# Idle products in three waits, one expert step placed earlier, and setup loads moved to the next block

## The diff under test

- `stay_warm(10, 5)` after the transposes of E, before its first products.
- In D: `stay_warm(6)` before and `stay_warm(5)` after the transposes (22 before them in batch 0, as ahead of the change), and `stay_warm(3, 3)` before the first score with experts, `stay_warm(40, 3)` without. 
- `SLOTS_F` has 14 slots among the 64 tiles in place of 15, so `EARLY` goes from 3 to 4: half-step 3 and the down product of expert 0 run before the scores.
- Of the nine split weights only the six of the attentions are split in the setup block. The other three (`wqB`, `w1C`, `wD`) are split in the second block: the high parts at the start of ScalarE's list, the low parts between VectorE's low parts of queries and keys and its first maxima.
- The 17 `first_loads` go from GpSimd's queue in the setup block to SyncE's in the second, followed there by the store of A's split weights and the 11 `plain_loads`, which were in the setup block.

```diff
--- before.py
+++ after.py
@@ -217,7 +217,7 @@
         first_loads += batch_inputs(0)
         PLAIN_IN = 16 * len(plain_loads)
 
-        SLOTS_F = [TILES * k // (2 * EXP - 1) for k in range(2 * EXP - 1)]
+        SLOTS_F = [TILES * k // (2 * EXP - 2) for k in range(2 * EXP - 2)]
         EARLY = 2 * EXP + 2 - len(SLOTS_F)
         batch = [0]
 
@@ -239,6 +239,7 @@
 
             return 2 * k + half if k else 1
 
+        ATTENTION_W, OTHER_W = list(split_to)[0:6], list(split_to)[6:]
         setup = ctx.enter_context(ExitStack())
         block = setup.enter_context(nc.Block())
 
@@ -250,21 +251,15 @@
                     sp.dma_start(xT_in, a["xT"][0]).then_inc(first_x_in, 16)
             sp.wait_ge(w_lo, 3)
             sp.dma_start(w_scratch[1], kept).then_inc(kept_E, 16)
-            for dst, src in plain_loads:
-                sp.dma_start(dst, src).then_inc(plain_in, 16)
-            sp.wait_ge(w_lo, 6)
-            sp.dma_start(w_scratch[0], att_w[:].bitcast(F32)).then_inc(kept_A, 16)
 
         @block.gpsimd
         def _(pool):
             nc.gpsimd.memset(neg_half[:], -0.5).then_inc(const_ok, 1)
             nc.gpsimd.memset(euler[:], math.e).then_inc(const_ok, 1)
-            for dst, src in first_loads:
-                pool.dma_start(dst, src).then_inc(first_in, 16)
 
         @block.scalar
         def _(act):
-            for n, r in zip(split_to, raw):
+            for n, r in zip(ATTENTION_W, raw):
                 act.wait_ge(split_in[n], 16)
                 nc.scalar.mul(split_to[n][0], r, DH ** -0.5 if n in ("wqA", "wqE") else 1.0).then_inc(w_hi, 1)
 
@@ -277,7 +272,8 @@
             nc.vector.memset(ones[:], 1.0).then_inc(const_ok, 1)
             nc.vector.memset(minus_max[:], 0.0).then_inc(const_ok, 1)
             nc.vector.memset(lift[:].bitcast(F32), 0.0).then_inc(const_ok, 1)
-            for i, ((h, l), r) in enumerate(zip(split_to.values(), raw)):
+            for i, (n, r) in enumerate(zip(ATTENTION_W, raw)):
+                h, l = split_to[n]
                 dve.wait_ge(w_hi, i + 1)
                 nc.vector.scalar_tensor_tensor(out=l, in0=r, scalar=DH ** -0.5 if i in (0, 3) else 1.0, in1=h.bitcast(F32),
                                                op0=ALU.mult, op1=ALU.subtract).then_inc(w_lo, 1)
@@ -289,6 +285,14 @@
 
         begin = ctx.enter_context(ExitStack())
         block = begin.enter_context(nc.Block())
+
+        @block.sync
+        def _(sp):
+            for dst, src in first_loads:
+                sp.dma_start(dst, src).then_inc(first_in, 16)
+            sp.dma_start(w_scratch[0], att_w[:].bitcast(F32)).then_inc(kept_A, 16)
+            for dst, src in plain_loads:
+                sp.dma_start(dst, src).then_inc(plain_in, 16)
 
         @block.tensor
         def _(pe):
@@ -334,6 +338,9 @@
         @block.scalar
         def _(act):
             h = next_head
+            for n, r in zip(OTHER_W, raw[len(ATTENTION_W):]):
+                act.wait_ge(split_in[n], 16)
+                nc.scalar.copy(split_to[n][0], r).then_inc(w_hi, 1)
             for n, (dst, bank) in enumerate(((kh[0], 2), (qh[0], 3), (kh[1], 4), (qh[1], 5))):
                 act.wait_ge(h["qk_mm"], n + 1)
                 nc.scalar.copy(dst, ps[:, bank, :]).then_inc(h["qk_hi"], 1)
@@ -354,6 +361,10 @@
             for n, (dst, hi, bank) in enumerate(((kl[0], kh[0], 2), (ql[0], qh[0], 3), (kl[1], kh[1], 4), (ql[1], qh[1], 5))):
                 dve.wait_ge(h["qk_hi"], n + 1)
                 nc.vector.tensor_tensor(dst, ps[:, bank, :], hi.bitcast(F32), ALU.subtract).then_inc(h["qk_lo"], 1)
+            dve.wait_ge(w_hi, len(split_to))
+            for n, r in zip(OTHER_W, raw[len(ATTENTION_W):]):
+                h_part, l_part = split_to[n]
+                nc.vector.tensor_tensor(l_part, r, h_part.bitcast(F32), ALU.subtract).then_inc(w_lo, 1)
             for q in range(TT):
                 dve.wait_ge(h["max"], q + 1)
                 at = 6 - 2 * (q % 2)
@@ -923,7 +934,8 @@
                     up(0, 6)
                     route(F_, "rF")
                     pe.wait_ge(idx_ok, past(idx_ok) + 1)
-                transpose_x(b, 3, x0, 0 if experts else 22)
+                transpose_x(b, 3, x0, 6 if experts else 22)
+                stay_warm(5)
                 pe.wait_ge(xl_ok, past(xl_ok) + 3)
                 for i in range(3):
                     mm3(ps[:, i, :], cols(split_w["wD"], slice(P * i, P * i + P)), XT).then_inc(s["qkv"], 1)
@@ -933,6 +945,7 @@
                         up_beside(j)
                         if j >= 3 and j % 2 == 1:
                             down_beside((j - 3) // 2)
+                stay_warm(3 if experts else 40, 3)
                 pe.wait_ge(s["v"], past(s["v"]) + 1)
                 for n in range(TILES):
                     e, i = divmod(n, 4)
@@ -998,6 +1011,7 @@
                 pe.wait_ge(xn_ok, past(xn_ok) + normed(0))
                 pe.transpose(OB[:, 0:CTX], cz[0:CTX, :], ident[0:CTX, 0:CTX]).then_inc(xt_mm, 1)
                 transpose_x(b, 4, x0, 0, 5)
+                stay_warm(10, 5)
                 begin_attention(att["E"], TT + 1)
                 attention(b, "E", TT + 1, next_values)
             batch[0] = BATCH
```

## The program it belongs to

```python
x = ln(x + L0_attn(x))          # A: 16 heads of 64, softmax over 512 keys
x = ln(x + L0_xattn(x, ctx))    # B: 16 heads of 8, 77 keys
x = ln(x + L0_ffn(x))           # C: 8 gelu experts, top 2
x = ln(x + L1_attn(x))          # D: softmax of scores, of which only the diagonal weighs V
x = ln(x + L1_xattn(ctx, x))    # E: queries from x, keys from x and ctx, 16 heads of 64
x = ln(x + L1_ffn(x))           # F: 8 gated experts, top 1, and one shared
```

```python
scores = einsum('neax,nebx->neab', Q, K)
A = softmax(scores, axis=2)     # weights: diagonal of A
out = diag(A)[..., None] * V
```

## Baseline

| | us |
|---|---|
| time, median of 3 runs (lowest to highest) | 1846.21 (1844.91 to 1847.32) |
| the profiled execution's own time | 1846.8 |
| span of its trace | 1844.4 |
| busy: TensorE (PE), VectorE (DVE), ScalarE (ACT), GpSimd (POOL) | 1629.1, 1359.1, 808.5, 848.2 |
| granted TensorE clock, mean over the span | 0.951 |
| chain that ended last, shares | PE 66%, DVE 20%, ACT 5% |

### One profiled run, no edit

How to read it: one execution, slowest core, us unless ns; L and a number is a source line. 1 busy time by engine, 2 the same in 40 slices (tenths; PEclk the granted TensorE clock), 3 DMA queues, 4 the chain that set the end, 5 groups by cost and what they waited for, 6 DMA issues and landing times.

```text
span 1844.4 us, 23998 instructions
## 1 busy us (share of the span) xinstructions
PE 1629.1 (88%) x9104; PEld 966.6 (52%) x9104; DVE 1359.1 (74%) x2211; ACT 808.5 (44%) x1363; POOL 848.2 (46%) x543
## 2 busy tenths in 40 slices
PE   3998888999997877899998878899999887779988
PEld 2446636455446645544545654645554574464455
DVE  4796686786886678688696679768779567967844
ACT  3442373444542365344443437344445244724421
POOL 2564362664663334266466224346645432516640
PEclk9999957999999999899999989889999998989999
DMA  9000220001000220001000220000100022000000
GB/s 352 1 1 1 84 66 14 1 35 47 1 1 11 92 45 4 19 1 69 12 1 1 80 46 23 19 1 1 69 12 1 1 81 58 12 6 1 1 1 6
DMA packets 30554, 58.90 MB, mean 32 GB/s; under 512 B 19234, under 2 KB 24106, under 8 KB 27881
## 3 DMA queue, kind: packets, MB, share of 16 engines
q1 hardware_dynamic: 29848, 56.61, 9.1%
q0 software_dynamic: 592, 0.77, 0.2%
HBM read 45.84 MB, written 11.53 MB: 31 GB/s over the span
## 4 chain that ended last, share of the span: by engine, by line
PE 66%; DVE 20%; ACT 5%; issue 3%; DMA 1%; POOL 1%; SPq 1%; DVEq 0%; ACTq 0%
PE ps L540 63%; ACT arena L1156 2%; DVE negm L1547 2%; DVE over_sum L1326 2%; DVE minus_max L1318 2%; DVE arena L1331 1%; PE ps L654 1%; PE ps L843 1%; DVE x L1452 1%; DVE arena L1496 1%; DVE arena L1420 1%; ACT arena L1070 1%; DMA arena_r<-k_scratch 1%; DVE arena L1486 1%; DVE negm L1417 1%
## 5 line engine op out<-in xcount | busy, mean ns | idle before, releaser
L457 POOL TENSOR_TENSOR arena<-arena 128x1024 f32<-128x1024 f32 x224 | 545.1, 2433 | 503.1 <-ACT arena L1070 485.6
L540 PE MATMUL ps<-arena_r 64*128 64x512 f32 (+3 forms) x2744 | 551.0, 434 | 33.3 <-DMA arena_r<-k_scratch 23.9
L1070 ACT ACTIVATE arena<-ps 128x1024 f32<-128x1024 f32 (+1 forms) x288 | 294.8, 1023 | 366.6 <-PE ps L540 366.6
L540 PEld LDWEIGHTS ps<-arena_r 64*128 64x128 f32 (+2 forms) x2744 | 260.5, 188 | 325.1 <-issue 137.7
L1318 DVE TENSOR_REDUCE minus_max<-ps 128x2 f32<-128x1024 f32 x224 | 269.6, 1203 | 120.1 <-PE ps L540 119.9
L540 PE MATMUL ps<-arena 128*64 128x512 f32 (+1 forms) x1152 | 298.3, 615 | 0.0
L1326 DVE RECIPROCAL over_sum<-ps 128x256 f32<-128x256 f32 x128 | 221.9, 1742 | 88.4 <-PE ps L540 88.0
L1156 ACT ACTIVATE arena<-ps,negm 128x512 f32<-128x512 f32 x256 | 174.2, 703 | 93.3 <-DVE negm L1547 93.2
L1547 DVE TENSOR_REDUCE negm<-ps 128x1 f32<-128x512 f32 x256 | 165.9, 679 | 45.4 <-PE ps L540 45.4
L510 POOL TENSOR_TENSOR arena<-arena,ident 128x512 f32<-128x512 f32 x64 | 81.5, 1273 | 200.5 <-ACT arena L1156 145.9
L540 PEld LDWEIGHTS ps<-arena 128*64 128x64 f32 (+1 forms) x1152 | 65.6, 136 | 119.9 <-issue 118.7
(11 more groups left out here) (239 smaller groups left out, 2325.2 us busy)
## 6 DMA issues: line engine op xcount, KB each, us to landing
att_w<-w_scratch SPq DMA_DIRECT2D x7, 3072.0 KB, 10.4
arena_r<-q_scratch SPq DMA_DIRECT2D x16, 256.0 KB
arena_r<-k_scratch SPq DMA_DIRECT2D x32, 128.0 KB
w_scratch<-arena SPq DMA_DIRECT2D x1, 3072.0 KB, 14.4
w_scratch<-att_w SPq DMA_DIRECT2D x1, 3072.0 KB, 21.6
att_wo<-woA_dram SPq DMA_DIRECT2D x4, 512.0 KB, 3.3
att_wo<-woE_dram SPq DMA_DIRECT2D x4, 512.0 KB, 11.8
q_scratch<-arena SPq DMA_DIRECT2D x8, 192.0 KB, 2.7
```

Of the source, the lines that this page charges most:

```text
L457: nc.gpsimd.tensor_tensor(acc[p % 2][0:r], first[0:r], pt[(nk * p + k) % SLOTS][0:r], ALU.add).then_inc(s["padd"], 1)
L540: return pe.matmul(out, lhsT, rhs, start=start, stop=stop, skip_group_check=True)
L1070: nc.scalar.activation(pt[i % SLOTS][0:n].rearrange("p (hh t) -> p hh t", hh=2), ps[0:n, 0:2, :], ACT.Exp).then_inc(s["prob"], 1)
```

## Measured

Faster: a run takes 2.9% less time than it did.

| | before | changed |
|---|---|---|
| time, median of 4 runs each (lowest to highest) | 1846.05 us (1844.91 to 1847.32) | 1794.99 us (1790.08 to 1797.37) |
| ratio, 95% interval | | 0.9713 (0.9698 to 0.9727) |
| the profiled execution's own time, its span | 1846.8, 1844.4 us | 1790.08, 1788.8 us |
| granted clock, mean over the span | 0.951 | 0.976 |
| busy PE, DVE, ACT, POOL | 1629.1, 1359.1, 808.5, 848.2 us | 1617.5, 1358.6, 808.2, 839.6 us |

The change made the kernel 51.1 us (2.9%) faster, where 30 us was forecast.

A forecast was written before the change was run, and what follows sets the result against it. The prediction took each stage's dependent chain as the bound, and twice TensorE's clock, halved after short waits. Its terms 4 + 12 + 15 = 31 us gave 1815 us; it predicted 1816 us, range 1804 to 1833 us.

The forecast's parts named there:

- 4 us at the start: Start: SyncE's queue and 2.05 us of splits leave the first block; first products about 5 us earlier, counted as 4 us.
- 12 us in the second attention E: Second attention: ten idle products fill TensorE's 2.43 us wait; 16 us saved over four batches, minus 4, net 12 us.
- 15 us in the diagonal stage D: Diagonal stage, three batches with experts: 5 us saved in each, 15 us in all.
- 4 us saved in each of four batches: Second attention: the slow run after the wait before the first context product goes, 4 us a batch, 16 us.
- one later wait may drop the clock instead: minus 4: Second attention: one later wait in that stage may now drop TensorE's clock instead, costing 4 us.
- Together 5 us a batch: Diagonal stage with experts: first scores' clock, step moved off VectorE and warm projections together 5 us a batch.
- the clock of the first scores: Diagonal stage: the first piece of scores takes 7.39 us, a later one of as many instructions 4.59; 2.5 us to gain.
- a late start: Diagonal stage: 0.5 us taken off the moved step's gain of about 2 us of VectorE's work.
- warm query and key projections: Diagonal stage with experts: a warm query and key projection gives 1 us a batch.
- First products about 5 us earlier, less 1 for the next barrier.: Start: first products about 5 us earlier, but the load list may hold the next barrier, so 4 us counted.
- The first batch's D: First batch's diagonal: 40 products fill 9 of TensorE's 10.14 us wait; scores are bound by ScalarE, so nothing comes back.
- The way to slower: Clock falls anyway: 40 products take 17 us, hold first scores 7 us; other fillers add 1 us each; about 1856 us.

## Review

### Why the prediction was right in kind and too small in size

The forecast was 1816 us (range 1804 to 1833) by three gains: 4 us at the start, 12 us in the second attention E, 15 us in the diagonal stage D. Measured: 1794.99 us, 51.1 us less than before and below the range. In the traces of the two profiled runs, 55.6 us apart, the three are 10.5, 23.4 and 22.4 us. Of the 25.3 us beyond the forecast's terms 9.7 lie in a later wait of E, 7.4 in D (most of them in the work moved out of the scores), 6.5 at the start and 1.7 in E's first products.

**The main cause is the clock of TensorE after short waits.** About two thirds of the gain (23.4 us in E, and by estimate three times 4.2 us in D, of 55.6) come from stretches at a granted clock of 0.50 (1.2 GHz) that are gone. In E they added up to 61 us over the four batches before the change and to 10 us after it, and half of the difference, 25.5 us, is about the 23.4 us gained. With the ten idle products ahead of E's first product taken out again they were 58 us, and E and what follows took 23.0 us longer; the kernel took 1810.86 us in place of 1794.99 us. The Trainium skill, TensorE: Matmul & The Clock Gate, Terms, puts the penalty at the throttled time times the share of pulses held back, which is one half here; in E this case agrees within a tenth (23.4 for 25.5 us). In D it does not: 13.3 us at 0.50 went from batch 1, and the clock's share of its gain is an estimated 4.2 us. TensorE also waits in those stretches: with the stage's idle products out it is busy 5.51 of the 7 us at the projections.

**"4 us saved in each of four batches, one later wait may drop the clock instead: minus 4."** This term of E is the step that failed most. The first part was sound: the first products of batch 1 took 14.46 us in place of 19.21, of batches 0 and 2 about 4.8 us less as well, of batch 3 3.3 us less, 17.7 us in all. The later wait (1.91 us, ahead of the row maxima's transposes, about 22 us into E before the change) was given the wrong sign. Batch 1, the only one that the forecast looked at closely, keeps its clock there before the change; batches 0 and 2 already spent 10.2 us at 0.50 at that place (batch 0 from 320 to 330 us) and batch 3 spent 3.4 us. After the change three batches have 3.4 us at 0.50 there and one has none, 10 us in all in place of 24. So the second term is plus 5.7 us (23.4 - 17.7, with whatever else changed behind E's first products) in place of minus 4.

**"Together 5 us a batch" in D.** The forecast added 2.5 us for the clock of the first scores, 2 us of VectorE's work less 0.5 us for a late start by the expert half-step moved ahead of them, and 1 us for warm query and key projections. Measured 7.5, 6.9 and 7.8 us. The clock of the first scores was sized right: an estimated 2.6 us. The warm projections gave 1.6 us, and with the stage's idle products out the time before the first score was longer by 1.5 us. The moved half-step was under-sized. The start was not late: the first score came at 628.4 us, straight behind the idle products, 13.2 us into the stage in place of 14.6 us. With the half-step back VectorE's work among the scores was 2.8 us more, and its worth to the stage is an estimated 3.5 us. The forecast also gave no name to what holds the clock at the first scores. It is the moved half-step: with it back among the scores and all idle products kept, those scores ran at 0.50 again, the stage took 106.8 us in place of 100.3 and the kernel 1813.22 us; with it in place and the stage's idle products out, they ran at 1.00.

**"First products about 5 us earlier, less 1 for the next barrier."** They came 10.5 us earlier, and the gain held until the first batch. The forecast took VectorE's end of setup as fixed but for its 2.05 us of moved splits. But VectorE waits for ScalarE, and ScalarE for the weights: the copy of the last one started 5.5 us earlier (12.38 for 17.91 us), for the most part since 17 small loads no longer share the DMA engines with it. With these alone back in GpSimd's queue it started at 16.63 us and the first product came 4.3 us later; where the other 1.2 us come from is open. In the kernel before they took 22.4% of the engines' time between 3 and 18 us to move 0.77 MB, beside 76.3% for 4.28 MB. The Trainium skill, DMA: Bandwidth & Descriptors, Queues, rings and completion order, says that an engine alternates between the queues it has work for, packet by packet; that each of the two queues moved packets in every microsecond from 4.8 to 18 us fits that, and no run shows the order on a single engine. What held the setup block open, SyncE's own issuing, was named rightly: with the plain loads alone issued there again (the traces show 10 of them, not 11), the weights were on time and the first product still came at 22.30 in place of 16.60 us. The next barrier, at the end of the second block, waits for SyncE as feared, but for about half a us: its last issue ends at 34.96 us and ScalarE's last copy at 34.47 us.

**The first batch's D** was forecast to give nothing, and gave 0.3 us: 40 idle products in 9.25 us inside the wait, behind them scores on whose chain ScalarE has 92%, before and after. The idle products kept the clock through the wait, in which it fell before the change, but not beyond: from about 7 us behind the first score on it was at 0.50 for 41.0 us in both kernels.

**The way to slower**, that the clock falls anyway and the 40 idle products, twice as long, hold the first batch's scores back, did not occur: they met a full clock and ended 1.02 us before their scores' data.

### What to carry to other kernels

Where a kernel is bound by TensorE behind a short wait, look at the granted clock for the 10 us behind it, in every repetition of the stage and not in one: the loss was near half of the time at 0.50 where TensorE was the bound, and less where it also waited. Fill such a wait with work that has to be done anyway before filling it with idle products; the moved half-step kept the clock and took an estimated 3.5 us out of the scores, 20 idle products in its place did not hold the stage's gain. At a block's end count the time of the queue that only issues transfers, and keep small loads in other queues away from the large ones that the first product needs.

### What the runs showed of the hardware that was not expected

- **A filled wait can move the slow stretch on.** With the half-step back and 20 idle products ahead of the scores the clock was 1.00 there, and fell for 3.4 us twice among the later scores of each of the three batches with experts, 44.0 and 64.5 us into the stage, where waits are 1.6 us or shorter and TensorE is busy 84 to 85% of the time (4.19 of the 6 us just ahead of the first fall); the stage took 108.8 us, 2.0 us more than with the wait open, where only one of the three batches had such a stretch.
- **The same stage comes with and without slow stretches.** The body of the kernel was the same when only the setup was edited, yet D of batch 1 took 100.3 or 103.3 us, and of batch 3 100.0 or 103.4 us, each time with two stretches of 3.4 us at 0.50 in the longer one. The changed kernel's own batch 2 has them too (103.5 us). These stages began at other moments, which may be what decides it; no run shows that. Whole runs vary too: four runs of the changed kernel spread over 7.3 us, four of the kernel before over 2.4 us, and seven of it on two other occasions over 5.5 and 8.7 us.
- **Issues slow down when much is under way, but not at once.** In the changed kernel SyncE's issues of the first two plain loads behind the 3 MB store of split weights took 0.43 us each, the third 0.92 us and the next five 1.2 to 1.3 us each (gateF, upF and downF: 1.25, 1.28, 1.23 us). In the kernel before seven issues behind such a store took 0.45 to 0.63 us each, and the next two 4.53 and 2.76 us.
